# Attention layer: the split of the negated row maxima moves behind the turn, and the two score units of a slot change places

### What does this kernel compute?

```python
q, k, v = proj(wq, bq), proj(wk, bk), proj(wv, bv)
q, k = _apply_rope(q, cos, sin), _apply_rope(k, cos, sin)
att = jnp.einsum('bhtd,bhsd->bhts', q, k) * (1.0 / np.sqrt(D))
att = jnp.where(causal[None, None], att, NEG_BIG)
att = jax.nn.softmax(att, axis=-1)
y = jnp.einsum('bhts,bhsd->bhtd', att, v)
...
x = _layernorm(x + einsum('btc,oc->bto', y, wp) + bp)
x = _layernorm(x + mx_quantized(x) @ mx_quantized(weight).T + bias)   # FP6 grid, blocks of 32
```

### What was edited?

The maxima of a group are turned whole, in float32, as 16 rows. ScalarE copies them out as the high bfloat16 part; VectorE, at its place `max_mid`, subtracts that part from the rows in PSUM and writes the second part. SyncE sends both parts for both halves, in four transfers of 8 rows' worth instead of two of 16. In each slot TensorE makes the maxima's unit first and the exponentials' unit second. ScalarE's two half copies of the rotation's swap lie in two slots each. Some places in the tables move.

```diff
-        negmax_part = sb("negmax_part", [P, 2, 2, 2, 2, NT], BF16)
-        maxrow = sb("maxrow", [32, 2, P], BF16)
+        maxrow = [sb(f"maxrow_{n}", [16, 2, P], BF16) for n in ("hi", "mid")]
...
-        ACT_AT = {"q_swap": (0, 5), "k_swap": (1, 7), "y_back": (1, 1), "q_hi": (1, 2), "q_mid": (1, 6), "k_hi": (2, 4), "k_mid": (2, 9),
+        ACT_AT = {"q_swap": [(0, 5), (0, 6)], "k_swap": [(1, 8), (1, 9)], "y_back": (1, 1), "q_hi": (1, 2), "q_mid": (1, 6), "k_hi": (2, 5), "k_mid": (2, 9),
                   "xd": (3, 8), "norm1": [(2, 0), (2, 1), (2, 2), (2, 3)],
-                  "norm2": [(0, 8), (0, 9), (1, 0), (1, 2)]}
-        DVE_AT = {"stats2": (0, 2), "moments2": (0, 4), "q_cos": (0, 6), "shift2": (0, 8),
-                  "stats1": (1, 6), "moments1": (1, 7), "k_cos": (1, 8), "shift1": (2, 0),
+                  "norm2": [(0, 8), (0, 9), (1, 0), (1, 4)]}
+        DVE_AT = {"max_mid": [(0, 5), (1, 5), (2, 6), (3, 5)],
+                  "stats2": (0, 2), "moments2": (0, 4), "q_cos": (0, 7), "shift2": (0, 8),
+                  "stats1": (1, 6), "moments1": (1, 7), "k_cos": (2, 0), "shift1": (2, 0),
                   "block_scales": (2, 4), "binades": (2, 6), "magic": (2, 7), "lower": (3, 4)}
-        POOL_AT = {"deviation2": (0, 5), "q_sin": (0, 7), "q_sum": (0, 8), "bias1": (1, 2), "q_rest": (1, 4), "q_lo": (1, 9),
-                   "deviation1": (1, 8), "k_sin": (2, 0), "k_sum": (2, 1), "over_scales": (2, 4),
+        POOL_AT = {"deviation2": (0, 5), "q_sin": (0, 8), "q_sum": (0, 9), "bias1": (1, 2), "q_rest": (1, 4), "q_lo": (1, 9),
+                   "deviation1": (1, 8), "k_sin": (2, 1), "k_sum": (2, 2), "over_scales": (2, 4),
...
             for s in range(2):
-                m = 64 * s + ROW
-                sp.dma_start(qs[par][m:m + 2, 2 * g:2 * g + 2, :], maxrow[16 * s:16 * s + 16, g % 2, :])\
-                    .then_inc(maxrow_in, 16)
+                for n in range(2):
+                    m = 64 * s + ROW + n
+                    sp.dma_start(qs[par][m:m + 1, 2 * g:2 * g + 2, :], maxrow[n][8 * s:8 * s + 8, g % 2, :])\
+                        .then_inc(maxrow_in, 16)
...
-                pe.wait_ge(max_split, NG * b + g + 1)
+                pe.wait_ge(max_done, SLOTS * (NG * b + g + 1))
                 use.take(pe)
-                nc.tensor.matmul(use.ps[0:32, 0:P],
-                                 negmax_part[:, g % 2, :, :, :, :].rearrange("p s a q i -> p (s a q i)"),
-                                 ident_bf[:, :], start=True, stop=True).then_inc(use.full, 1)
+                nc.tensor.transpose(use.ps[0:16, 0:P], negmax[:, g % 2, :, :, :].rearrange("p s q i -> p (s q i)"),
+                                    ident).then_inc(use.full, 1)
...
                     for k in range(SLOTS):
-                        softmax_bank(b, g, k, par)
                         if g < 2:
                             score_unit(b, g + 2, k, par)
                         elif not is_at(b, B - 1):
                             score_unit(b + 1, g - 2, k, 1 - par)
+                        softmax_bank(b, g, k, par)
...
-            def swap(f, use, which):
+            def swap(f, use, which, halves=(0, 1)):
...
-                for to, at in ((0, 64), (64, 0)):
+                for h in halves:
+                    to, at = 64 * h, 64 - 64 * h
                     last = nc.scalar.activation(rot_b[to:to + 64, which, :], use.ps[at:at + 64, :],
                                                 ACT.Identity, bias=bcol[at:at + 64, which:which + 1])
-                last.then_inc(swapped, 1)
+                if 1 in halves:
+                    last.then_inc(swapped, 1)
...
-                nc.scalar.activation(maxrow[:, g % 2, :], use.ps[0:32, 0:P], ACT.Copy).then_inc(use.free, 1)
+                nc.scalar.activation(maxrow[0][:, g % 2, :], use.ps[0:16, 0:P], ACT.Copy).then_inc(max_hi_done, 1)
...
-            def split_maxima(b, g):
-
-                n = NG * b + g + 1
-                dve.wait_ge(max_done, SLOTS * n)
-                hi, whole = negmax_part[:, g % 2, :, 0, :, :], negmax[:, g % 2, :, :, :]
-                V.tensor_copy(hi, whole).then_inc(max_hi_done, 1)
-                dve.wait_ge(max_hi_done, n)
-                V.tensor_tensor(negmax_part[:, g % 2, :, 1, :, :], whole, hi, ALU.subtract).then_inc(max_split, 1)
+            def split_maxima(b, g, use):
+
+                dve.wait_ge(max_hi_done, NG * b + g + 1)
+                V.tensor_tensor(maxrow[1][:, g % 2, :], use.ps[0:16, 0:P], maxrow[0][:, g % 2, :], ALU.subtract)\
+                    .then_inc(use.free, 1)
...
                         if g < 2:
                             row_maxima(b, g + 2, k)
-                            if k == SLOTS - 1:
-                                split_maxima(b, g + 2)
                         elif not last:
                             row_maxima(b + 1, g - 2, k)
-                            if k == SLOTS - 1:
-                                split_maxima(b + 1, g - 2)
                         what = order.get((g, k))
+                        if (g, k) == DVE_AT["max_mid"][g] and not (last and g == NG - 1):
+                            split_maxima(*((b, g + 1) if g < NG - 1 else (b + 1, 0)), misc_use(b, "max", g))
```

More of the change, by code:

```diff
@@ L167, in build_layer @@
         max_hi_done = sem("max_hi_done")
-        max_split = sem("max_split")
         exp_full = sem("exp_full")
@@ L525, in softmax_bank @@
                 if k == 0:
-                    pe.wait_ge(maxrow_in, 32 * (NG * b + g + 1))
+                    pe.wait_ge(maxrow_in, 64 * (NG * b + g + 1))
                 if not (is_at(b, 0) and g == 0 and k < 2):
@@ L665, in copy_misc @@
                 nc.scalar.activation(dst, use.ps[:, 0:width], ACT.Copy).then_inc(use.free, 1)
-            def swap(f, use, which):
-                use.filled(act)
-                if not is_at(f, 0):
-                    act.wait_ge(parts_out[which], PARTS_OUT[which] * f)
-                for to, at in ((0, 64), (64, 0)):
+            def swap(f, use, which, halves=(0, 1)):
+                if 0 in halves:
+                    use.filled(act)
+                    if not is_at(f, 0):
+                        act.wait_ge(parts_out[which], PARTS_OUT[which] * f)
+                for h in halves:
+                    to, at = 64 * h, 64 - 64 * h
                     last = nc.scalar.activation(rot_b[to:to + 64, which, :], use.ps[at:at + 64, :],
                                                 ACT.Identity, bias=bcol[at:at + 64, which:which + 1])
-                last.then_inc(swapped, 1)
+                if 1 in halves:
+                    last.then_inc(swapped, 1)
             def split_hi(f, which):
@@ L689, in max_rows @@
                 if not (is_at(b, 0) and g == 0):
-                    act.wait_ge(maxrow_in, 32 * n)
-                nc.scalar.activation(maxrow[:, g % 2, :], use.ps[0:32, 0:P], ACT.Copy).then_inc(use.free, 1)
+                    act.wait_ge(maxrow_in, 64 * n)
+                nc.scalar.activation(maxrow[0][:, g % 2, :], use.ps[0:16, 0:P], ACT.Copy).then_inc(max_hi_done, 1)
             def exponentials(b, g, k):
@@ L747, in body @@
                         if has_front(b):
[L748 to L751, removed]
+                            for h in range(2):
+                                if (g, k) == ACT_AT["q_swap"][h]:
+                                    swap(b + 2, misc_use(b, "q"), 0, (h,))
+                                if (g, k) == ACT_AT["k_swap"][h]:
+                                    swap(b + 2, misc_use(b, "k"), 1, (h,))
                             if (g, k) == ACT_AT["q_hi"]:
@@ L951, in _ @@
                 row_maxima(0, 0, u)
-            split_maxima(0, 0)
             for u in range(SLOTS):
                 row_maxima(0, 1, u)
-            split_maxima(0, 1)
+                if u == 3:
+                    split_maxima(0, 0, BEFORE["max"])
             def body(b, par):
```

### What does the profiler show before the change?

How to read it: one execution, slowest core, us unless ns; L and a number is a source line. 1 busy time by engine, 2 the same in 40 slices (tenths; PEclk the granted TensorE clock), 3 DMA queues, 4 the chain that set the end, 5 groups by cost and what they waited for, 6 DMA issues and landing times.

```text
span 428.0 us, 8169 instructions
## 1 busy us (share of the span) xinstructions
PE 351.3 (82%) x2817; PEld 184.0 (43%) x2817; DVE 350.4 (82%) x847; ACT 269.8 (63%) x526; POOL 257.7 (60%) x323
## 2 busy tenths in 40 slices
PE   4437999998979988998979988998979999987502
PEld 2113545553445543453445544453445555532301
DVE  3949998888979899888979898888978999853472
ACT  3420878676757876577757876577747676877121
POOL 7082556365875579466875579476864376539451
PEclk9757999999999999999999999999999999999955
DMA  4394701651047021651049111652046000000000
GB/s 162 104 143 116 110 16 35 134 97 38 2 105 131 6 64 37 124 81 61 4 106 118 18 62 39 130 74 64 2 104 110 27 1 3 28 26 26 0 25 26
DMA packets 27377, 27.41 MB, mean 64 GB/s; under 512 B 4072, under 2 KB 25192, under 8 KB 26664
## 3 DMA queue, kind: packets, MB, share of 16 engines
q1 hardware_dynamic: 25368, 25.31, 28.3%
q10 hardware_dynamic: 1968, 1.58, 1.9%
HBM read 17.96 MB, written 8.39 MB: 62 GB/s over the span
## 4 chain that ended last, share of the span: by engine, by line
PE 47%; DVE 23%; ACT 10%; DMA 7%; POOL 6%; issue 4%; SPq 3%; ACTq 0%; POOLq 0%; DVEq 0%
PE val_ps L557 12%; PE exp_ps L537 12%; DVE negmax L813 9%; PE max_ps L516 9%; PE misc L486 4%; ACT prob L698 4%; DMA qs<-maxrow 4%; PE max_ps L519 3%; ACT rot_b L673 3%; PE misc L479 3%; PE misc L472 3%; ACT x L710 2%; POOL rnd L1088 2%; DVE negmax_part L833 2%; POOL part L451 2%
## 5 line engine op out<-in xcount | busy, mean ns | idle before, releaser
L813 DVE TENSOR_REDUCE negmax<-max_ps 128x1 f32<-128x384 f32 (+2 forms) x448 | 215.8, 528 | 33.6 <-PE max_ps L519 31.9
L698 ACT ACTIVATE prob<-exp_ps 128x512 f32<-128x512 f32 x320 | 183.6, 594 | 69.8 <-PE exp_ps L537 66.7
L1058 POOL TENSOR_SCALAR_AFFINE_SELECT prob<-prob 128x512 f32<-128x512 f32 (+1 forms) x160 | 88.7, 558 | 119.1 <-ACT prob L698 118.4
L537 PE MATMUL exp_ps<-qs,ks 128*128 128x128 bf16 (+3 forms) x512 | 122.6, 302 | 20.0 <-ACT prob L698 13.9
L516 PE MATMUL max_ps<-ks,qs 128*128 128x384 bf16 (+3 forms) x512 | 125.1, 308 | 13.3 <-DMA ks<-k_parts 9.8
L557 PE MATMUL val_ps<-prob,val 128*32 128x512 f32 (+3 forms) x1024 | 88.6, 441 | 1.0 <-POOL prob L1058 1.0
L537 PEld LDWEIGHTS exp_ps<-qs,ks 128*128 128x128 bf16 x512 | 41.0, 97 | 102.9 <-ACT prob L698 73.4
L519 PE MATMUL max_ps<-causal_bf,ident_bf 128*128 128x256 bf16 (+1 forms) x320 | 82.2, 257 | 0.0
L516 PEld LDWEIGHTS max_ps<-ks,qs 128*128 128x128 bf16 x512 | 49.4, 99 | 35.5 <-issue 12.2
L710 ACT ACTIVATE x<-x,nmr,rstd 128x128 f32<-128x128 f32 x60 | 28.7, 487 | 31.2 <-DVE nmr L869 31.2
L519 PEld LDWEIGHTS max_ps<-causal_bf,ident_bf 128*128 128x128 bf16 x320 | 32.0, 100 | 19.9 <-issue 1.4
(11 more groups left out here) (82 smaller groups left out, 378.8 us busy)
## 6 DMA issues: line engine op xcount, KB each, us to landing
ks<-k_parts SPq DMA_DIRECT2D x42, 128.0 KB, 4.9
q_parts<-part SPq DMA_DIRECT2D x24, 128.0 KB, 1.8
k_parts<-part SPq DMA_DIRECT2D x21, 128.0 KB, 1.8
qs<-q_parts SPq DMA_DIRECT2D x14, 192.0 KB
xT<-xT SPq DMA_DIRECT2D x8, 256.0 KB, 3.2
x_res<-x SPq DMA_DIRECT2D x8, 256.0 KB, 4.3
y<-x SPq DMA_DIRECT2D x8, 256.0 KB, 2.4
qs<-q_parts SPq DMA_DIRECT2D x14, 128.0 KB
```

Of the source, the lines that this page charges most:

```text
L537: last = nc.tensor.matmul(exp_ps[k % 2][:, at:at + T - j * P], ks[par][:, p, s, j * P:(j + 1) * P], qs[par][:, p, j * P:T], start=True, st ...
L698: nc.scalar.activation(prob[g % 2][:, k, :], exp_ps[k % 2][:, :], ACT.Exp, scale=EXP_SCALE).then_inc(exp_done, 1)
L813: return V.tensor_reduce(to, scores, X, ALU.max, negate=True)
L1058: G.affine_select(out=at, in_=at, compare_op=ALU.is_ge, fill=0.0, base=0, pattern=pattern, channel_multiplier=-1).then_inc(masked, 1)
```

### How long did it take before?

| | |
|---|---|
| median of 3 runs | 430.59 us |
| profiled execution, its own time | 429.75 us |
| its span | 428.0 us |
| mean granted TensorE clock | 0.95 |
| PE busy | 351.3 us (82%) |
| DVE busy | 350.4 us (82%) |
| ACT busy | 269.8 us (63%) |
| POOL busy | 257.7 us (60%) |
| PE of the chain that ended last | 47% |
| DVE, ACT, DMA, POOL of that chain | 23%, 10%, 7%, 6% |

### Did it help?

Slower: a run takes 1.7% more time than it did.

The changed kernel takes 439.29 us (median of 4, 436.07 to 442.95) against 430.88 us before: a ratio of 1.0172, 95% interval 1.0114 to 1.0231. It is slower, by 5 to 10 us. (A ratio here leaves disturbed executions out, so it need not equal the quotient of two medians.)

A forecast was written before the change was run, and what follows sets the result against it. VectorE, the fullest engine, was taken to set the pace: 24 us less, of which other waits take perhaps a third, less 9 us for issues, plus a few us from the order, about 9 us less: 421.5 us (411 to 431).

The forecast's parts named there:

- VectorE's relief: Maxima's cast and subtraction leave VectorE, one 0.25 to 0.3 us subtraction replaces them: 0.75 us less per group, 24 us in all.
- a third for other waits: Of the 24 us less work on VectorE, other waits take perhaps a third.
- a few us from the order: Maxima's unit first in each slot was to give a few us in the sum.
- the premise that VectorE is the fullest engine of the steady part: In the steady part VectorE's own order of work sets the pace; maxima take 113.6 of 194 us.
- the issue term: At each batch's start, two more SyncE issues add about 1.2 us ahead of the exponentials, some 9 us in all.
- these groups: Groups whose rows landed in time may begin to wait; such waits so far sum to only 5.0 us.
- The order was to feed VectorE: Maxima's unit first stops TensorE sitting before the exponentials' bank; addresses part of VectorE's 31.9 us of waits for L519.
- The way to the other side: Rows land 1.5 to 2 us late in each of 32 groups, giving 437 us; slower by over 0.3% had 0.17.

### Why was the prediction wrong?

The forecast was 421.5 us (411 to 431) and faster with a chance of 0.75; measured were 439.29 us, 1.7% slower than before.

**The main cause.** The change sends the rows of the maxima in four transfers instead of two. SyncE issues them one behind the other, 0.63 us each, between the last input and the first exponentials of a group. With the same rows in two transfers, each to two partitions 64 apart, and nothing else altered, the changed kernel took 414.11 us: 25.2 us less, and 3.6% faster than the kernel before (ratio 0.9637, 0.9586 to 0.9687). The kernel before, given four transfers and nothing else, came out 2.8% slower (1.0235 to 1.032).

**VectorE's relief was right.** Forecast were 24 us less work and 0.25 to 0.3 us for the new subtraction. The profile shows 325.7 instead of 350.4 us, and 269 ns.

**What the rest of the change is worth came out near the forecast, but not term by term.** The sum had 24 us, less a third for other waits, plus a few us from the order: about 18 us. With two transfers the kernel gained 16.8 us on the one before. That the two numbers agree may be luck in part: the third was a guess, the 16.8 us hold the 0.2 us a group that the new form of the transfers saves, and the premise that VectorE is the fullest engine of the steady part does not hold (153 to 347 us of the kernel before: TensorE busy 173.7 us, VectorE 171.9 us). The order of the units may be a part of the 16.8 us: with the exponentials' unit put first again the changed kernel went from 439.3 to 444.4 us, about 5 us slower, at a granted clock of 0.93 against 0.95. That was measured with four transfers; what the order brings with two was not run.

**The step that failed is the size of the issue term.** It was put at 1.2 us for two more issues in each of 8 batches, 9 us; it measured 25.2 us. (This is between four transfers of 8 rows and two of 16 rows in a new form, whose block of issues is also 0.2 us shorter than that of the old two; in the kernel before, the old form against four cost 12 us.) Two things made the term short:

- It was counted once a batch, where the chain of before showed a transfer ahead of the exponentials. A path that is just hidden in the other groups was taken as free. But the change shortens the groups (the 20 of the middle took 237.5 us before and 222.7 us with two transfers) and lengthens the path of the rows at the same time, so TensorE waited for rows in 20 groups (31.5 us) instead of in 6 (5.0 us). The prediction had named these groups and gave them no number in the sum.
- The block of issues was a little dearer than taken: four take 2.66 us, the two of the kernel before 1.28 us, so two more cost 1.4 us and not 1.2. This is the smaller part.

More of it was lost outside the middle, where groups are short. The profiled spans with four and with two transfers differ by 25.5 us. Of these 10.2 us lie in the 20 groups of the middle (232.9 against 222.7 us), 0.5 us a group. The other 15.3 us lie around them, 5.3 us of it ahead of ScalarE's first copy of `y` (64.4 against 59.1 us).

**Not all of it is issue time.** In 15 of the 20 groups the rows landed 1.68 us after their last issue began, in the other five after 2.0 to 5.2 us. What goes beyond 1.68 us makes up some 7 of the 31.5 us (the longest wait, 4.1 us at the second group of all, is one of them), and with two transfers some 1.5 of the 5.3 us. Whether the number of transfers lengthens the landings stays open.

**The order was to feed VectorE.** VectorE's waits for score banks were to fall from 31.9 us; they rose to 61.3 us. TensorE works in order, and while it stands before a group's rows it fills no bank beyond the one in front. With two transfers its waits for rows fell by 26.2 us and VectorE's for banks by 26.1 us, to 35.2 us, so even then they did not fall below those of the kernel before; with the old order and four transfers they were 79.5 us.

**The way to the other side was named and given too little weight.** It put 1.5 to 2 us of lateness on 32 groups, 437 us. The measured mean is 1.6 us, in 20 groups and not in 32: 31.5 us, which is 26.5 us more than before. Set against the 16.8 us that the rest gained, this makes some 10 us more, and 8.4 us were measured. That 437 us lay so close is luck: 1.5 to 2 us on 32 groups are 48 to 64 us, and less the 24 us they would have given 455 to 471 us. It blamed VectorE's late place and the four issues alike. The runs set the issues apart: the subtraction moved two slots earlier brought nothing (438.74 us). VectorE then waited 14.3 us for ScalarE's copy, and at a batch's start SyncE had first to send the last part of `k` anyway; in its trace, at one such start, the rows' first transfer was issued 4.6 us after the subtraction had ended. Leaving the second part's transfer out, which removes both the subtraction from the path and two issues, gave 416.71 us, no better than two transfers with the subtraction in the path (414.11 us).

**Sending the high parts early gave back 5.6 of the 25.2 us**: 433.66 us. In the groups in mid-batch it hides two issues behind the wait for VectorE; at a batch's start all four stand behind the write of `k_parts` in the same queue, and TensorE's weight load still waited 2.17 us there.

ScalarE's halved swaps were not run alone, so their part in the 16.8 us stays open.

### To carry to other kernels

Count the instructions on the queue between the last producer and the first consumer, and price each by its row in the profile: here a transfer of 2 KB cost an issue of 0.63 us, one of 4 KB no more, and issues on one queue add up in a row. Look also at what stands ahead of them in that queue: a write that waits for another engine holds back all that come after it. When a change both shortens the period and lengthens a hidden path, sum the path link by link for the shortest group, not for the average one. One transfer with a strided destination can replace two; here that alone turned 1.7% slower into 3.6% faster. Whether issuing the transfers from two engines' queues would do the same was not run.

### What did the runs show of the hardware?

- The issue time of a transfer depends on its form, not on its bytes alone: 0.61 to 0.63 us for 16 rows (4 KB) to two neighbouring partitions, 0.62 to 0.70 us for 8 rows (2 KB) to one partition, with single ones up to 1.6 us, and 0.49 to 0.54 us for 16 rows (4 KB) to two partitions 64 apart. Why was not tried.
- The Trainium skill, page "DMA: Bandwidth & Descriptors", section "Issuing engines are not separate DMA queues", says that the sequencer's time to start a DMA is usually small relative to the DMA itself. Here it is not: one issue took 0.62 us of the 1.68 us from its start to the landing, and four in a row took 2.66 us.
- 64 more transfers of the same bytes raised the page's packets from 27377 to 28273, which is 14 for each more transfer.
- The same small rows landed 1.68 us after their last issue began in 15 of the changed kernel's 20 late groups, and after 2.00 to 5.23 us in the other five. The longest was at the second group of the first batch, where transfers of `ks` are issued right behind them; with two transfers that landing took 4.0 us. Why was not tried.
